# Softmax reciprocals kept in PSUM, one small subtraction moved to GpSimd, and a new order of the pieces on four engines

## The chip, the cores and the metric

One Trainium2 chip, eight cores, one program on all of them. Each core works on its own part of the tokens and no core waits for another. The metric is device time in microseconds (us) of the slowest of the eight cores. PE is TensorE (matmuls), DVE VectorE, ACT ScalarE, POOL GpSimd, SP SyncE, which here only issues transfers.

## The reference

Two blocks, each followed by a residual and a layer norm. The first is a small attention (16 heads of 8). The second, which takes nearly all of the time, is six layers of local attention and a gated feed-forward:

```python
for i in range(DEPTH):                                   # 6 layers, 16 heads of 64, windows of 32
    q, k, v = split(shift_tokens(x) @ Wqkv[i])
    q, k = l2norm(q) * q_scale, l2norm(k) * k_scale      # then rotary with a scale
    p = softmax(mask(q @ k.T * 8))                       # own window and the one before it
    x = (p @ v) @ Wo[i] + x
    xn = layernorm(shift_tokens(x)) * g + b
    a, gate = split(xn @ W1[i] + b1)
    x = (a * gelu(gate)) @ W2[i] + b2 + x
```

## The kernel before

Each core holds 384 tokens as three chunks of 128. The work of a layer is cut into units: a unit is one chunk times four heads (two pairs), so there are 12 units in a layer and 72 in all. Float32 precision is reached in bf16 by splitting a word into a high part and a low part: `lower_...` pieces subtract the high part and keep the rest.

A unit n goes through these pieces: `project` (queries and keys, 0 and 1) and `values` on PE; `squared` on ACT and its `lower_squares` on POOL; `products` on DVE (rotary: cosine part `rsum`, sine part `rsin`); a transfer that crosses lanes, and `add` on POOL; `sum_squares` on PE; `floor_squares` on DVE, `log_norms` and `norms` on ACT (the reciprocal norms `rn`), `lower_norms` (`rn_lo`, 128x4), `spread_norms` on PE, which spreads them over the keys' columns, `normalise_keys` on DVE; `scores` on PE; `find_peaks` and `shift` on DVE; `exponents` on ACT, which also sums; `invert_sums`, `divide`, `lower_probs`, `turn` (a transpose) on DVE; `mix` in two halves on PE; `keep_heads` on ACT and DVE.

The feed-forward of chunk m runs in between, a piece at a time: `out_project` 0 to 3, `residual`, `ln_centre`, `ln_square`, `ln_var`, `ln_log`, `ln_rstd`, `ln_scale`, `ln_shift`, `up` (gate half), `gates` on ACT with a table load before and after it, `up` (other half), `hidden`, `down`, `next_x`. One chunk's pieces come once in four units.

The order is written out by hand. Every engine has its own loop over the same `step` and, inside it, a list of lines `unit(step, lead, piece)` or `chunk(step, since, piece)`; the line does the piece for unit `step + lead`, or for the chunk that ended `since` steps ago. An engine works its list strictly in that order and waits at semaphores. A piece later in the list, or of a smaller lead, thus comes later on its engine. What stands in which PSUM bank also sets waits: bank 3 (`B_S`) and bank 4 hold the scores in columns 0 to 127, bank 2 (`B_NORM`) holds both the sums of squares and the spread norms, so that `sum_squares` of a unit waits for `normalise_keys` of the unit before it.

Of the kernel before, what the change touches and what calls it, by code (L numbers as in the profile page):

```python
# [17 lines left out]
ALU = mybir.AluOpType  # L18
# [3 lines left out]
P = 128  # L22
# [40 lines left out]
UNITS = DEPTH * LAYER_UNITS  # L63
# [57 lines left out]
def build(nc, ins, out):  # L121
    with ExitStack() as ctx:
        def sb(name, shape, dt=F32):
            return ctx.enter_context(nc.sbuf_tensor(name, shape, dt))
# [54 lines left out]
        total = sb("total", [P, R3, 4])  # L179
        rtotal = sb("rtotal", [P, R2, 4])  # L180
        pn = sb("pn", [P, R2, COLS])
        pT = sb("pT", [P, R3, COLS])
        V_RING, BEFORE_RING = 4, 2 * QUADS
        v_own = sb("v_own", [P, V_RING, COLS])
        v_before = sb("v_before", [P, BEFORE_RING, COLS])
# [264 lines left out]
        def _(pe):  # L450
# [195 lines left out]
            def scores(n):  # L646
# [112 lines left out]
            for step in STEPS:  # L759
                fill(step)  # L760
                first_last_norm(step, 1, z_variance)
                unit(step, -3, mix, 1)
                chunk(step, 3, ln_var)
                early_chunk(step, 4, up, 0, f_gate, f_up)
                unit(step, 1, values)
                chunk(step, 2, out_project, 2)
                chunk(step, 1, out_project, 0)
                norm_a(tick(step))
                first_last_norm(step, 0, z_centre)
                unit(step, 2, sum_squares)  # L770
                unit(step, 3, project, 1)
# [3 lines left out]
                chunk(step, 2, out_project, 3)  # L775
                unit(step, -2, mix, 0)
                early_chunk(step, 3, up, 1, f_xn, f_gates)
                fill(step)
                fill(step)
                unit(step, 1, scores)  # L780
                chunk(step, 2, ln_centre)
                unit(step, 2, spread_norms)
                fill(step)
# [14 lines left out]
        def _(act):  # L798
# [177 lines left out]

            for step in STEPS:
                first_last_norm(step, 1, z_square)
                chunk(step, 3, ln_square)
                unit(step, -3, keep_heads)  # L980
# [3 lines left out]
                norm_a(tick(step))  # L984
                unit(step, 2, log_norms)
                unit(step, 3, squared, 1)
                unit(step, 2, norms)
                unit(step, 3, squared, 0)
                first_last_norm(step, 2, z_rstds)
                chunk(step, 4, next_tokens)  # L990
                next_rotary(step + 1, 4)
                early_chunk(step, 3, table, GELU)
                early_chunk(step, 3, gates)
                early_chunk(step, 3, table, LN_EXP)
                unit(step, 0, exponents)
            table(LAST_FF, GELU)
# [9 lines left out]
        def _(dve):  # L1006
# [216 lines left out]

            for step in STEPS:
                unit(step, 2, floor_squares)
                unit(step, -2, turn)
                chunk(step, 3, ln_scale)
                unit(step, -1, invert_sums)
                chunk(step, 3, ln_shift)
                unit(step, 0, shift)  # L1230
                norm_a(tick(step))
                unit(step, -1, divide)
                early_chunk(step, 4, next_x)
                chunk(step, 2, residual)
                unit(step, 2, lower_norms)
                unit(step, 3, products, 1, 1)
                unit(step, 3, products, 0, 1)
                unit(step, 3, products, 0, 0)
                unit(step, -1, lower_probs)
                unit(step, 3, products, 1, 0)  # L1240
                unit(step, 2, normalise_keys)
                unit(step, 1, find_peaks)
                unit(step, -2, keep_heads)
                first_last_norm(step, 3, z_scale)
                early_chunk(step, 3, hidden)
            hidden(LAST_FF - 1)
# [7 lines left out]
        def _(pool):  # L1254
# [15 lines left out]
            def add(n, c):  # L1270
                pool.wait_ge(cosined[c], n + 1)
                pool.wait_ge(lanes_crossed[n % R4], 32 * (n // R4 + 1))
                l, s, qd = place(n)
                u = unused(l, s)
                pool.tensor_tensor(pairs_of(rsum[:, n % R4, c, :])[:, :, u:], pairs_of(rsum[:, n % R4, c, :])[:, :, u:],  # L1275
                                   pairs_of(crossed[:, n % R4, c, :])[:, :, u:], ALU.add).then_inc(rotsum[c], 1)

            def lower_values(n):
# [38 lines left out]
            for step in STEPS:  # L1317
                unit(step, 1, add, 0)
                next_weights(step - 1, 1)
                first_norm(tick(step), 6, lower_x)  # L1320
                chunk(step, 3, z_add)
                unit(step, 3, lower_squares, 1)
                unit(step, 2, add, 1)
                chunk(step, 4, next_tokens)
                unit(step, 3, lower_squares, 0)
                unit(step, 1, lower_values)
# [63 lines left out]
```

## Time and profile before

| what | before |
|---|---|
| median of 3 runs | 437.41 us (437.3 to 439.11) |
| the profiled execution | 438.56 us |
| its span on the slowest core (core 0) | 436.8 us |
| spans of the eight cores | 430.2 to 436.8 us |
| first and last `find_peaks` (start) | 48.6 and 410.4 us |

The span is from the first to the last instruction of a core. The profiled execution's time is 1.76 us more than the longest span, and 1.15 us more than the median of the runs. Between the first and the last `find_peaks` the kernel is in its regular part: 72 units, one after the other, 5.1 us apart. Before it stands the first block, behind it the feed-forward of the last chunks and the last layer norm.

### The profile page before, as it was taken

The numbers are of one execution on the slowest core, as the hardware profiler recorded it, in microseconds if no ns is written. First come the engines' busy times: TensorE is split into PE (matmuls) and PEld (weight loads), VectorE is DVE, ScalarE is ACT, GpSimd is POOL, SyncE is SP. The second block draws the span as 40 slices with busy tenths as digits, with TensorE's granted clock in tenths as the row PEclk, the third lists the DMA queues.
The fourth block names the chain that finished last, engine by engine and source line by source line (L and its number), as shares of the span: only waits on it lengthen the run. The fifth ranks groups of instructions, "written<-read, shape, count | busy, mean of one in ns | idle before, by whom it ended". The sixth has DMA issues, their size and how long they took to land.

```text
span 436.8 us, 23117 instructions; the slowest of 8 cores (430.2 to 436.8 us)
## 1 busy us (share of the span) xinstructions
PE 391.0 (90%) x8769; PEld 315.6 (72%) x8785; DVE 391.0 (90%) x1223; ACT 323.9 (74%) x1278; POOL 294.3 (67%) x441
## 2 busy tenths in 40 slices
PE   8887889999989999989898989999998989889786
PEld 3665656777877788768787877787777877677575
DVE  4775799999999779999999999999999999999823
ACT  3573576788788758788879797878888787868625
POOL 0474888885779666588795878875887957576300
PEclk9996999999999569999999999999999999999969
DMA  7700353343544313433434433344433432122100
GB/s 205 237 2 26 104 140 114 112 130 110 149 115 116 125 60 130 130 121 114 134 114 136 130 107 120 111 136 146 129 113 114 133 108 90 61 82 78 43 2 18
DMA packets 36108, 47.46 MB, mean 109 GB/s; under 512 B 6688, under 2 KB 24992, under 8 KB 36000
## 3 DMA queue, kind: packets, MB, share of 16 engines
q1 hardware_dynamic: 35424, 45.64, 34.0%
q8 instruction: 72, 1.18, 1.2%
q10 hardware_dynamic: 576, 0.35, 0.3%
q14 instruction: 36, 0.29, 0.3%
HBM read 18.24 MB, written 0.20 MB: 42 GB/s over the span
## 4 chain that ended last, share of the span: by engine, by line
DVE 52%; PE 18%; issue 17%; ACT 7%; DMA 3%; DVEq 1%; POOL 0%; SPq 0%; ACTq 0%; POOLq 0%
DVE rsin L1116 7%; DVE rsum L1116 7%; DVE pn L1165 6%; DVE peak L1144 4%; DVE keys L1134 4%; DVE pT L1172 4%; DVE rn_lo L1127 3%; DVE pn L1159 3%; DVE heads L1182 3%; PE PS L695 3%; DMA crossed<-rsin 3%; DVE hid L1206 3%; DVE sh L1150 2%; PE PS L715 2%; DVE sumsq_sb L1121 2%
## 5 line engine op out<-in xcount | busy, mean ns | idle before, releaser
L1267 POOL TENSOR_TENSOR sq_lo<-sq 128x256 bf16<-128x256 f32 (+1 forms) x144 | 92.9, 645 | 83.2 <-ACT sq L883 82.3
L1275 POOL TENSOR_TENSOR rsum<-rsum,crossed 128x256 f32<-128x256 f32 (+1 forms) x144 | 108.6, 754 | 11.2 <-DMA crossed<-rsin 9.5
L908 ACT ACTIVATE pe<-sh,rn 128x64 f32<-128x64 f32 x288 | 96.3, 337 | 3.3 <-DVE sh L1150 2.8
L695 PE MATMUL PS<-pT,v_before 32*128 32x64 bf16 x1584 | 65.2, 192 | 4.7 <-DVE pT L1172 3.1
L598 PE MATMUL PS<-xs,w_qkv 128*128 128x128 bf16 (+1 forms) x864 | 67.8, 220 | 0.8 <-ACT v_own L917 0.5
L695 PE MATMUL PS<-pT,v_own 32*128 32x64 bf16 x1584 | 63.8, 190 | 0.7 <-issue 0.7
L883 ACT ACTIVATE sq<-PS 128x256 f32<-128x256 f32 (+1 forms) x144 | 51.7, 360 | 13.2 <-PE PS L598 12.7
L695 PEld LDWEIGHTS PS<-pT,v_before 32*128 32x128 bf16 x1584 | 43.8, 94 | 21.5 <-DVE pT L1172 6.8
L1116 DVE TENSOR_TENSOR rsum<-PS,rot 128x256 f32<-128x256 f32 (+1 forms) x144 | 56.1, 392 | 0.0
L598 PEld LDWEIGHTS PS<-xs,w_qkv 128*128 128x128 bf16 x864 | 53.7, 100 | 2.9 <-issue 1.4
L908 ACT ACTIVATION_READ_ACCUMULATOR pe<-sh,rn 128x1 f32 x288 | 54.4, 189 | 0.0
L1116 DVE TENSOR_TENSOR rsin<-PS,rot 128x256 f32<-128x256 f32 (+1 forms) x144 | 51.0, 392 | 2.9 <-ACT sq L883 2.9
L715 PE MATMUL PS<-heads,wo 128*128 128x128 f32 (+1 forms) x288 | 47.2, 290 | 0.5 <-DVE heads L1182 0.5
L1281 POOL TENSOR_TENSOR v_own<-v_own 128x256 bf16<-128x256 f32 x72 | 46.9, 651 | 0.0
L695 PEld LDWEIGHTS PS<-pT,v_own 32*128 32x128 bf16 x1584 | 45.5, 94 | 0.8 <-issue 0.8
L954 ACT ACT_TABLE_LOAD x34 | 43.6, 1283 | 0.6
L611 PE MATMUL PS<-w_qkv,xs 128*128 128x256 bf16 x216 | 37.4, 282 | 5.7 <-DVE rsum L1116 4.2
L1159 DVE TENSOR_TENSOR pn<-pe,rtotal 128x256 f32<-128x256 f32 x72 | 42.4, 589 | 0.0
L927 ACT ACTIVATE heads<-PS 64x64 f32<-64x64 f32 (+1 forms) x96 | 26.7, 303 | 20.6 <-PE PS L695 20.1
L1260 POOL TENSOR_TENSOR w_qkv<-w_qkv 128x384 bf16<-128x384 f32 x48 | 41.5, 867 | 0.0
L1165 DVE TENSOR_TENSOR pn<-pn 128x256 bf16<-128x256 f32 x72 | 41.3, 573 | 0.1
L715 PEld LDWEIGHTS PS<-heads,wo 128*128 128x128 f32 x288 | 39.6, 200 | 1.5 <-issue 0.7
(129 smaller groups left out, 915.0 us busy)
## 6 DMA issues: line engine op xcount, KB each, us to landing
crossed<-rsin SPq DMA_DIRECT2D x144, 128.0 KB, 2.4
w_qkv<-in_w_qkv SPq DMA_DIRECT2D x48, 192.0 KB, 2.9
v_before<-v_own SPq DMA_DIRECT2D x72, 96.0 KB, 2.1
w<-in_w SPq DMA_DIRECT2D x18, 192.0 KB, 2.7
wo<-in_wo SPq DMA_DIRECT2D x12, 256.0 KB, 3.2
v_before<-v_own SPq DMA_DIRECT2D x48, 32.0 KB, 1.9
rot<-in_rot SPq DMA_DIRECT2D x1, 768.0 KB, 6.4
wq_a_sb<-in_wq_a ACTq DMA_DIRECT2D x1, 256.0 KB, 4.0
```

Of the source, the lines that this page charges most:

```text
L598: last = pe.matmul(PS[:, B_PROJ + c, j * P + u:(j + 1) * P], part(w_qkv[:, l % 2, 2 * qd + j, c * P:(c + 1) * P], a), part(xs[:, tokens(s) ...
L695: last = pe.matmul(out[:, g, j, half], v[side][k, j * P:(j + 1) * P, a], p[k, j, side, b], start=(side == 0 and i == 0), stop=(side == 1 a ...
L715: last = pe.matmul(PS[:, f_bank(m), columns(s, F_MIX)], wo[:, l % 2, hp, :], heads[:, hp, rest(s)], start=(hp == 0), stop=(hp == PAIRS - 1))
L883: act.activation(pairs_of(sq[:, n % R3, c, :])[:, :, u:], pairs_of(PS[:, B_PROJ + c, 0:COLS])[:, :, u:], ACT.Square).then_inc(squares[c], 1)
L908: last = act.activation(pe_[:, n % R3, cols], sh[:, n % R3, cols], ACT.Exp, scale=rn[:, n % R4, 2 * j + h:2 * j + h + 1], accum_out=total[ ...
L954: act.preload_act_table_set(name)
L1116: dve.tensor_tensor(pairs_of(out[:, n % R4, c, :])[:, :, u:], pairs_of(PS[:, B_PROJ + c, 0:COLS])[:, :, u:], table, ALU.mult).then_inc((co ...
L1159: dve.tensor_tensor(by_head(pn[:, n % R2, :]), by_head(pe_[:, n % R3, :]), rtotal[:, n % R2, :].unsqueeze(2).to_broadcast([P, 4, 2 * WIN]) ...
L1165: dve.tensor_tensor(part(words, LOW), words, part(words, HIGH), ALU.subtract).then_inc(probs, 1)
L1267: pool.tensor_tensor(pairs_of(sq_lo[:, n % R3, c, :])[:, :, u:], pairs_of(words)[:, :, u:], pairs_of(part(words, HIGH))[:, :, u:], ALU.sub ...
L1275: pool.tensor_tensor(pairs_of(rsum[:, n % R4, c, :])[:, :, u:], pairs_of(rsum[:, n % R4, c, :])[:, :, u:], pairs_of(crossed[:, n % R4, c, ...
L1281: pool.tensor_tensor(part(words, LOW), words, part(words, HIGH), ALU.subtract).then_inc(v_parts, 1)
```

## The change

Three edits. First, the reciprocal of the softmax sums no longer goes to its own SBUF tile `rtotal`, but to four columns of PSUM bank 3, beside the scores, and `divide` reads it there. Since PE writes that bank, two waits are added: `scores(n)` waits for `divide(n - 2)`, and `invert_sums(n)` waits until `scores(n + 1)` is done. Second, `lower_norms` goes from DVE to POOL. Third, the lists of all four engines are made anew; the number of all other pieces is unchanged.

```diff
-        rtotal = sb("rtotal", [P, R2, 4])
+        SUMS_LAG = 1
+        SUMS = slice(COLS, COLS + 4)
...
             def scores(n):
...
+                if n > SUMS_LAG:
+                    pe.wait_ge(normed, n - SUMS_LAG)
...
-            def lower_norms(n):
-                dve.wait_ge(rnorm, n + 1)
-                if n >= R4:
-                    dve.wait_ge(spread_norm, n - R4 + 1)
-                dve.tensor_tensor(rn_lo[:, n % R4, :], rn[:, n % R4, 4:8], part(rn[:, n % R4, 4:8], HIGH), ALU.subtract).then_inc(rn_parts, 1)
...
             def invert_sums(n):
                 dve.wait_ge(exps, n + 1)
-                dve.reciprocal(rtotal[:, n % R2, :], total[:, n % R3, :]).then_inc(recips, 1)
+                dve.wait_ge(scored, min(n + SUMS_LAG + 1, UNITS))
+                dve.reciprocal(PS[:, B_S, SUMS], total[:, n % R3, :]).then_inc(recips, 1)
 
             def divide(n):
                 dve.wait_ge(recips, n + 1)
                 dve.tensor_tensor(by_head(pn[:, n % R2, :]), by_head(pe_[:, n % R3, :]),
-                                  rtotal[:, n % R2, :].unsqueeze(2).to_broadcast([P, 4, 2 * WIN]), ALU.mult).then_inc(normed, 1)
+                                  PS[:, B_S, SUMS].unsqueeze(2).to_broadcast([P, 4, 2 * WIN]), ALU.mult).then_inc(normed, 1)
...
+            def lower_norms(n):
+                pool.wait_ge(rnorm, n + 1)
...
+                pool.tensor_tensor(rn_lo[:, n % R4, :], rn[:, n % R4, 4:8], part(rn[:, n % R4, 4:8], HIGH), ALU.subtract).then_inc(rn_parts, 1)
```

What the new lists do is seen in the instructions. DVE before, one step from `floor_squares` to `keep_heads` in the step behind a gate (`rn_lo` is `lower_norms`, `pn<-pe,rtotal` is `divide`, `rtotal<-total` is `invert_sums`, `sh` is `shift`, `pT<-pn` is `turn`):

```order
L1121 TENSOR_SCALAR sumsq_sb<-PS 128x8
L1172 STREAM_TRANSPOSE pT<-pn 128x256
L1155 RECIPROCAL rtotal<-total 128x4
L1150 TENSOR_TENSOR sh<-PS,peak 128x256
L1159 TENSOR_TENSOR pn<-pe,rtotal 128x256
L1217 SCALAR_TENSOR_TENSOR x<-PS,vec,xm 128x96
L1127 TENSOR_TENSOR rn_lo<-rn 128x4
L1116 TENSOR_TENSOR rsin<-PS,rot 128x256 x2
L1116 TENSOR_TENSOR rsum<-PS,rot 128x256
L1165 TENSOR_TENSOR pn<-pn 128x256
L1116 TENSOR_TENSOR rsum<-PS,rot 128x256
L1134 TENSOR_TENSOR keys<-rsum,PS 128x2x128
```

DVE with the change, the same place:

```order
L1205 SCALAR_TENSOR_TENSOR hid<-PS,vec,gate 128x96 x3
L1171 STREAM_TRANSPOSE pT<-pn 128x256
L1154 RECIPROCAL PS<-total 128x4
L1148 TENSOR_TENSOR sh<-PS,peak 128x256
L1125 TENSOR_SCALAR sumsq_sb<-PS 128x8
L1158 TENSOR_TENSOR pn<-pe,PS 128x256
L1216 SCALAR_TENSOR_TENSOR x<-PS,vec,xm 128x96
L1120 TENSOR_TENSOR rsin<-PS,rot 128x256
L1164 TENSOR_TENSOR pn<-pn 128x256
L1120 TENSOR_TENSOR rsin<-PS,rot 128x256
L1120 TENSOR_TENSOR rsum<-PS,rot 128x256
L1142 TENSOR_REDUCE peak<-PS 128x4
```

`rn_lo` is gone from the list; the reciprocal and the shift stand ahead of `floor_squares` instead of behind it, the transpose at the end of the step instead of near its start, and `find_peaks` (`peak<-PS`) has come ahead of `normalise_keys`.

ACT with the change, from the squares of the step ahead of a gate to the heads behind it (`sq` is `squared`, `rn` is `norms`, `gate` is `gates`, `pe,total` is `exponents`):

```order
L887 ACTIVATE sq<-PS 128x256
L892 ACTIVATE lognorm_sb<-sumsq_sb 128x8
L887 ACTIVATE sq<-PS 128x256
L900 ACTIVATE rn<-lognorm_sb 128x8
L958 ACT_TABLE_LOAD
L954 ACTIVATE gate<-PS,vec 128x96 x3
L958 ACT_TABLE_LOAD
L912 ACTIVATE pe,total<-sh,rn 128x64 x4
L931 ACTIVATE heads<-PS 64x2x2x64
```

Before, the first of the two `sq` rows stood between `rn` and the table load; otherwise the table loads, the gate and the exponents follow each other as before. POOL with the change, one step (`w_qkv` is the split of a weight of the next layer, `rsum` is `add`):

```order
L1265 TENSOR_TENSOR sq_lo<-sq 128x256
L1285 TENSOR_TENSOR v_own<-v_own 128x256
L1273 TENSOR_TENSOR rsum<-rsum,crossed 128x256
L1258 TENSOR_TENSOR w_qkv<-w_qkv 128x384
L1265 TENSOR_TENSOR sq_lo<-sq 128x256
L1280 TENSOR_TENSOR rn_lo<-rn 128x4
L1273 TENSOR_TENSOR rsum<-rsum,crossed 128x256
```

The new `rn_lo` stands behind `sq_lo` of the next unit, and that behind the weight's split; the rest of the step has the same six pieces as before.

## Rows read from the trace of the kernel before

**Rows 1.** The page: busy time of each engine

```profile
PE 391.0 (90%) x8769; PEld 315.6 (72%) x8785; DVE 391.0 (90%) x1223; ACT 323.9 (74%) x1278; POOL 294.3 (67%) x441
```

**Rows 2.** Busy time by stretch (stretch, its us, busy and instructions of each engine, clock)

```profile
48.60:410.40 361.80, 332.25 (x8075) 272.74 (x8081) 349.01 (x1116) 288.88 (x1191) 270.94 (x410) 0.98 0.38 116
184.00:244.00 60.00, 55.23 (x1392) 45.60 (x1391) 59.07 (x193) 49.92 (x206) 47.63 (x73) 1.00 0.41 125
```

**Rows 3.** Waits from 64 to 390 us (us in total, times, longest)

```profile
POOL sq_lo L1267 <- ACT sq L883: 72.3, 51, 3.8
...
DVE sumsq_sb L1121 <- PE PS L628: 2.7, 4, 1.3
```

**Rows 4.** Cores: span and mean granted clock

```profile
core 0: 436.8 us, clock 0.965
...
core 3: 430.2 us, clock 0.982
```

**Rows 5.** Groups of instructions by line (busy us, mean ns, idle before)

```profile
L1159 DVE TENSOR_TENSOR pn<-pe,rtotal 128x256 f32<-128x256 f32 x72 | 42.4, 589 | 0.0
...
L1127 DVE TENSOR_TENSOR rn_lo<-rn 128x4 bf16<-128x4 f32 x72 | 32.9, 457 | 1.0 <-ACT rn L896 1.0
...
L1155 DVE RECIPROCAL rtotal<-total 128x4 f32<-128x4 f32 x72 | 10.4, 145 | 0.4 <-ACT pe L908 0.4
```

**Rows 6.** Single lines: ns of one, least/median/most

```profile
L1159 DVE TENSOR_TENSOR pn<-pe,rtotal x72: 409/500/943, 53.5 to 415.5; 128x256 f32<-128x256 f32 x72
...
L1127 DVE TENSOR_TENSOR rn_lo<-rn x72: 147/460/691, 42.2 to 405.7; 128x4 bf16<-128x4 f32 x72
...
L1134 DVE TENSOR_TENSOR keys<-rsum,PS x72: 336/405/422, 44.6 to 407.1; 128x256 f32<-128x256 f32 x52, 128x192 f32<-128x192 f32 x20
```

**Rows 7.** DVE in order of time, steps 201 to 222 us (start, us)

```profile
201.12 0.17 DVE L1121 TENSOR_SCALAR sumsq_sb<-PS 128x8 f32<-128x8 f32 x1
...
201.61 0.39 DVE L1150 TENSOR_TENSOR sh<-PS,peak 128x256 f32<-128x256 f32 x1
201.92 0.50 DVE L1159 TENSOR_TENSOR pn<-pe,rtotal 128x256 f32<-128x256 f32 x1
202.34 0.57 DVE L1127 TENSOR_TENSOR rn_lo<-rn 128x4 bf16<-128x4 f32 x1
202.83 0.74 DVE L1116 TENSOR_TENSOR rsin<-PS,rot 128x256 f32<-128x256 f32 x2
...
205.92 0.17 DVE L1121 TENSOR_SCALAR sumsq_sb<-PS 128x8 f32<-128x8 f32 x1
...
211.08 0.17 DVE L1121 TENSOR_SCALAR sumsq_sb<-PS 128x8 f32<-128x8 f32 x1
...
217.00 0.16 DVE L1121 TENSOR_SCALAR sumsq_sb<-PS 128x8 f32<-128x8 f32 x1
```

**Rows 8.** ACT in order of time, the step with a gate

```profile
211.28 0.21 ACT L888 ACTIVATE lognorm_sb<-sumsq_sb 128x8 f32<-128x8 f32 x1 [0.62 <-DVE sumsq_sb L1121]
...
211.76 0.38 ACT L883 ACTIVATE sq<-PS 128x256 f32<-128x256 f32 x1
212.15 1.28 ACT L954 ACT_TABLE_LOAD   x1
...
216.81 0.19 ACT L908 ACTIVATION_READ_ACCUMULATOR pe<-sh,rn 128x1 f32 x1
```

**Rows 9.** Two lines of POOL: ns of one, least/median/most

```profile
L1260 POOL TENSOR_TENSOR w_qkv<-w_qkv x48: 822/827/1302, 18.8 to 342.3; 128x384 bf16<-128x384 f32 x48
...
L1281 POOL TENSOR_TENSOR v_own<-v_own x72: 606/612/799, 48.3 to 408.2; 128x256 bf16<-128x256 f32 x72
```

**Rows 10.** PE in order of time: scores, then the spread of norms

```profile
202.45 0.28 PE L657 MATMUL PS<-mask_sb,ident_b_sb 128*128 128x128 bf16 x2
...
203.05 0.25 PE L641 MATMUL PS<-ident_b_sb,rn 128*64 128x128 bf16 x2
...
203.39 0.26 PE L695 MATMUL PS<-pT,v_before 32*128 32x64 bf16 x6
```

More of the change, by code:

```diff
@@ L761, in _ @@
                 first_last_norm(step, 1, z_variance)
-                unit(step, -3, mix, 1)
+                unit(step, -3, mix, 0)
+                early_chunk(step, 4, up, 1, f_xn, f_gates)
+                unit(step, 0, scores)
+                chunk(step, 3, ln_centre)
+                fill(step)
+                unit(step, -3, mix, 1)
+                unit(step, 1, spread_norms)
+                early_chunk(step, 4, up, 0, f_gate, f_up)
+                first_last_norm(step, 0, z_centre)
+                chunk(step, 1, out_project, 0)
+                norm_a(tick(step))
                 chunk(step, 3, ln_var)
-                early_chunk(step, 4, up, 0, f_gate, f_up)
                 unit(step, 1, values)
                 chunk(step, 2, out_project, 2)
-                chunk(step, 1, out_project, 0)
-                norm_a(tick(step))
-                first_last_norm(step, 0, z_centre)
+                fill(step)
+                unit(step, 3, project, 1)
                 unit(step, 2, sum_squares)
-                unit(step, 3, project, 1)
+                chunk(step, 2, out_project, 3)
                 chunk(step, 1, out_project, 1)
@@ L774, in _ @@
                 unit(step, 3, project, 0)
[L775 to L782, printed above, removed]
                 fill(step)
@@ L977, in _ @@
             for step in STEPS:
+                chunk(step, 5, next_tokens)
+                early_chunk(step, 4, table, GELU)
+                early_chunk(step, 4, gates)
+                early_chunk(step, 4, table, LN_EXP)
                 first_last_norm(step, 1, z_square)
+                unit(step, -1, exponents)
                 chunk(step, 3, ln_square)
+                norm_a(tick(step))
                 unit(step, -3, keep_heads)
@@ L983, in _ @@
                 chunk(step, 3, ln_rstd)
-                norm_a(tick(step))
+                unit(step, 3, squared, 1)
+                next_rotary(step + 1, 4)
+                first_last_norm(step, 2, z_rstds)
                 unit(step, 2, log_norms)
-                unit(step, 3, squared, 1)
+                unit(step, 3, squared, 0)
                 unit(step, 2, norms)
[L988 to L995, printed above, removed]
             table(LAST_FF, GELU)
@@ L1224, in _ @@
             for step in STEPS:
+                unit(step, -1, invert_sums)
+                norm_a(tick(step))
+                unit(step, 0, shift)
                 unit(step, 2, floor_squares)
-                unit(step, -2, turn)
                 chunk(step, 3, ln_scale)
-                unit(step, -1, invert_sums)
                 chunk(step, 3, ln_shift)
-                unit(step, 0, shift)
-                norm_a(tick(step))
                 unit(step, -1, divide)
                 early_chunk(step, 4, next_x)
+                unit(step, 3, products, 1, 1)
                 chunk(step, 2, residual)
-                unit(step, 2, lower_norms)
-                unit(step, 3, products, 1, 1)
+                unit(step, -1, lower_probs)
                 unit(step, 3, products, 0, 1)
                 unit(step, 3, products, 0, 0)
-                unit(step, -1, lower_probs)
+                unit(step, 1, find_peaks)
                 unit(step, 3, products, 1, 0)
+                unit(step, -2, keep_heads)
                 unit(step, 2, normalise_keys)
-                unit(step, 1, find_peaks)
-                unit(step, -2, keep_heads)
+                early_chunk(step, 3, hidden)
                 first_last_norm(step, 3, z_scale)
-                early_chunk(step, 3, hidden)
+                unit(step, -1, turn)
             hidden(LAST_FF - 1)
@@ L1276, in add @@
                                    pairs_of(crossed[:, n % R4, c, :])[:, :, u:], ALU.add).then_inc(rotsum[c], 1)
+            def lower_norms(n):
+                pool.wait_ge(rnorm, n + 1)
+                if n >= R4:
+                    pool.wait_ge(spread_norm, n - R4 + 1)
+                pool.tensor_tensor(rn_lo[:, n % R4, :], rn[:, n % R4, 4:8], part(rn[:, n % R4, 4:8], HIGH), ALU.subtract).then_inc(rn_parts, 1)
             def lower_values(n):
@@ L1317, in _ @@
             for step in STEPS:
+                unit(step, 2, lower_squares, 0)
+                chunk(step, 5, next_tokens)
+                unit(step, 0, lower_values)
                 unit(step, 1, add, 0)
-                next_weights(step - 1, 1)
-                first_norm(tick(step), 6, lower_x)
+                next_weights(step - 2, 1)
                 chunk(step, 3, z_add)
                 unit(step, 3, lower_squares, 1)
+                first_norm(tick(step), 6, lower_x)
+                unit(step, 2, lower_norms)
                 unit(step, 2, add, 1)
-                chunk(step, 4, next_tokens)
-                unit(step, 3, lower_squares, 0)
-                unit(step, 1, lower_values)
 def laid_out(i):
```

## The prediction

> **What bounds the kernel now.** I read the page's busy line first [rows 1]: PE and DVE are both busy for 391.0 us of 436.8, so the page alone cannot say which of them sets the pace. The table by stretch can. Between the first and the last `find_peaks` lie 361.8 us, 83% of the span, and in a stretch of them at full clock (184 to 244 us) DVE is busy for 59.07 of 60 us, PE for 55.23, ACT for 49.92 and POOL for 47.63 [rows 2]. The list of waits agrees: in 64 to 390 us DVE's longest total wait is 2.7 us, whereas POOL waits 72.3 us for ACT's squares [rows 3]. So in the regular part DVE is the bound, with PE close behind: PE has 361.8 - 332.25 = 29.55 us without work there, DVE only 12.8. Last, the cores: core 0 ends 6.6 us after core 3 with a lower mean clock, 0.965 against 0.982 [rows 4]. The metric is of the slowest core; I assume that such a loss stays.
>
> **What the change takes from DVE.** Two instructions per unit, 72 units.
>
> `lower_norms` leaves DVE. It works on 4 columns, yet takes 457 ns in the mean [rows 5], between 147 and 691 [rows 6]; an instruction of 8 columns, `sumsq_sb`, takes 0.17 us [rows 7]. So most of it is waiting inside the instruction; POOL is the engine that works on SBUF beside it, and I take that as the reason without being able to show it. Instructions overlap a little: this one runs 0.57 us, but the next starts 0.49 us after it [rows 7], so I take 0.08 off the mean: 0.38 x 72 = 27 us. Bounds: 0.147 x 72 = 11 us, if the wait inside it moves to its neighbour, and 0.457 x 72 = 33.
>
> `divide` now reads one operand from PSUM. With two SBUF operands it takes 589 ns in the mean [rows 5], least 409, median 500, most 943 [rows 6]. `keys<-rsum,PS` is the same operation on the same shape with one SBUF and one PSUM operand, and never takes more than 422 [rows 6]; `shift`, a PSUM and an SBUF operand broadcast, takes 0.39 us [rows 7]. No row shows a broadcast from PSUM; I take the nearest, 0.405: (0.589 - 0.405) x 72 = 13 us. Bounds: nothing, if a broadcast from PSUM is slow, to 13.
>
> Here a rule speaks against the edit. [Rows 6] show that a PSUM operand costs nothing: 409 ns for the least disturbed SBUF form, 405 for the median of the PSUM form. The Trainium skill (VectorE: DVE Perf Modes, section on the TRN2 errata) gives VectorE 58 fixed cycles from SBUF and 120 from PSUM at 0.96 GHz; by it, an estimate, the PSUM form is 65 ns longer, 4.7 us in 72 units, and this edit would bring 8 us rather than 13. The trace of this kernel shows no such step.
>
> `invert_sums` writes to PSUM instead of SBUF. It takes 145 ns [rows 5]; the other few-column instruction that touches PSUM, `sumsq_sb`, takes 0.17 [rows 7]. That bounds the cost at 0.025 x 72 = 2 us, and from below at nothing. I take nothing.
>
> DVE is thus relieved of 27 + 13 = 40 us (11 to 46), 0.56 us of a step.
>
> **What the change gives to POOL.** 72 instructions of 128x4. POOL takes 827 ns for 384 columns and 612 for 256 [rows 9], 0.215 us per 128 columns; carried down to 4 columns that is 0.19 us (estimate from these two rows), 14 us in all, against 72.3 us of waiting [rows 3] and fewer collisions with DVE. Hidden, but no longer on an engine where nothing is queued ahead: see the third rival.
>
> **What the new waits cost.** `scores(n)` waits for `divide(n - 2)`. Behind it on PE stand the second half of `mix`, `spread_norms`, `values` and the rest of PE's step; for it waits `find_peaks(n)`. In the new DVE list, between that `divide` and that `find_peaks` stand two `rsin`, one `rsum` and `lower_probs`. In the old trace a pair of `rsin` runs 0.74 us [rows 7], one `rsum` is half of it, and `lower_probs`, a form like `divide`, is at least 0.41 [rows 6]: less 0.08 of overlap for each, 1.3 us. `scores` takes 203.05 - 202.45 = 0.60 us on PE [rows 10]. With 0.1 for each of two hand-overs (an estimate, from the 0.2 between the starts of `sumsq_sb` and its logarithm, 0.17 of which is work [rows 7, 8]) 0.5 us are in hand, enough if PE stands ready. I take nothing here. `invert_sums(n)` waits for `scores(n + 1)`, done nearly a step before; nothing.
>
> **What the new order gives back.** The gate. On ACT, the two table loads, the gate and the exponents stand in one row, and DVE's `invert_sums` waits for their end. Today a step with a gate runs as follows [rows 7, 8]: `floor_squares` at 211.08, the logarithm of it at 211.28, a further `squared` at 211.76 to 212.15, then the table, and the exponents end at 217.00. DVE meanwhile has 5.92 us of work (211.08 to 217.00) and does not wait; its waits at the reciprocal are 0.4 us in the whole run [rows 5]. With the change that `squared` stands ahead of the logarithm, so exponents end 5.92 - 0.39 = 5.53 us after `floor_squares` begins. But in DVE's list the reciprocal and the shift now stand ahead of `floor_squares`: 0.31 for the shift (201.61 to 201.92 [rows 7]) and about 0.1 for the reciprocal. From one reciprocal to the next, the step with a gate can't be shorter than 5.53 + 0.41 + 0.05 for the hand-over = 6.0 us, while DVE's work in it shrinks to 5.92 - 0.56 = 5.36. So 0.64 us is given back, in the 16 chunks whose gate is in the loop (all but the last two): 10 us. Bounds: 0, if PE's earlier projections let ACT start early, to 20, if `squared` or `gates` waits for PE.
>
> The other steps: DVE had 4.80 us (201.12 to 205.92 [rows 7]), and comes to 4.80 - 0.56 = 4.24. PE's mean work in a step is 55.23/60 of 5.0 = 4.6 us ([rows 2]; some 12 steps in the 60 us), a gate's step with `up` and `down` having more of it and the others less. The two engines now stand within a few tenths, and each waits for the other's hand-overs: PE for `divide`, `keys` and `rsum`, DVE for `scores`, `spread_norms` and `mix`. I take 0.1 us for each of the 56 steps without a gate, 6 us; bounds 0 and 0.36, where PE's mean work sets the step, 20 us.
>
> **Sum.** 438.56 - 40 + 10 + 6 = 414.6 us for a profiled execution; the median of the runs stands 1.15 lower, at 413.4. I forecast **413 us**. Start and end of the kernel (48.6 and 26.4 us) are chains of single pieces in which order matters little; I take no change.
>
> **The rivals.**
>
> PE becomes the bound and nothing else binds. DVE's 40 us all go, the gate's wait is hidden, and PE's 29.55 us without work [rows 2] vanish: 438.56 - 29.55 - 1.15 = 408, and down to 398, as a busy PE still counts fill time. For it: DVE has hardly a wait today. Against: the gate's row on ACT.
>
> Only the instruction is moved, not the time. If the wait inside `rn_lo` passes to `lower_probs`, which still has two SBUF operands, DVE is relieved of 11 + 13 = 24 us less 16 given back: 429. For it: POOL works as much as before. Against: `divide` then no longer competes either.
>
> Slower: `lower_norms` on POOL sits in a ring that closes once in each step: `floor_squares`, logarithm and `norms`, `lower_norms`, `spread_norms`, `normalise_keys`, `sum_squares`, `floor_squares`. On POOL the weight's split (0.83) and `sq_lo` (0.61, the size of `v_own`) [rows 9] can stand ahead. The ring without a queue: 0.2 + 0.5 to the end of `norms` [rows 8], 0.19, 0.34 of spread [rows 10], 0.4 of keys [rows 6], turn, reciprocal and shift with 0.8, five hand-overs of 0.1: 2.9 us. With 1.44 us in front it is 4.4, about a step. It decides from 2.1 us on, when an `add` (of the size of `v_own`, 0.61) is in front as well: then a step of 5.1 and, with the gates' 10 us, 438 + 10 = 448. Against: POOL is idle for a fifth of the time, which lets it run ahead.
>
> No change: an engine's waits eat the whole 40 us; the same ring at about 5.0.
>
> **How the numbers follow.** The forecast's case (408 to 424) has 0.55, PE as the bound (398 to 408) 0.15, the small gain (424 to 435) 0.13, no change 0.06, slower 0.11. Within 0.5%, what a measurement of this kernel can tell from no change, is 435.2 to 439.6. Faster: 0.83; same 0.06; slower 0.11. The range that leaves out no more than 0.2 is 400 to 434; that of the likeliest case alone 408 to 424.
>
> **What would show it.** Right: `divide` at 0.39 to 0.43 us, never above 0.5; no `rn_lo` on DVE and 0.15 to 0.25 us on POOL; DVE busy for about 350 us with new waits, the longest at the reciprocal, for ACT's exponents, about 0.6 us each and 16 times; steps without a gate near 4.35 us. Wrong: `lower_probs` above 0.6 us in the mean, waits of PE's `spread_norms` for POOL in most steps, `find_peaks` waiting for `scores`, or a PE whose clock falls more often.

## The result, and the profile after

The changed kernel takes 420.48 us (median of 4 runs, 418.71 to 422.91) against 437.36 (435.49 to 439.11) for the kernel before beside it: ratio 0.9625, 95% interval 0.9587 to 0.9662, or 16.9 us less. The forecast was 413 with a range of 400 to 434: the side and the range hold, but of the 24 us forecast 17 came.

In some executions some pairs of cores ran a long stretch at a granted clock of 0.81, which goes with about 10 us more for the changed kernel and about 5 for the kernel before, so where kernels of different runs are compared I give the median span of the cores with a mean clock of 0.975 or more ("full clock") and of those at 0.905 to 0.925 ("lowered clock") apart.

The page of the changed kernel (core 6, span 416.9 us, the execution 418.71), its busy line, which answers to [rows 1], and the chain that ended last:

```profile
PE 383.0 (92%) x8769; PEld 314.0 (75%) x8785; DVE 358.3 (86%) x1151; ACT 325.5 (78%) x1278; POOL 290.2 (70%) x513
...
PE 59%; ACT 24%; issue 6%; DVE 4%; DMA 2%; SPq 2%; POOL 1%; ACTq 0%; DVEq 0%; POOLq 0%
```

The same lines of the kernel before: the busy line is [rows 1], and its chain, which was not among the rows, read:

```profile
DVE 52%; PE 18%; issue 17%; ACT 7%; DMA 3%; DVEq 1%; POOL 0%; SPq 0%; ACTq 0%; POOLq 0%
```

The bound has changed hands: DVE carried half of the chain and now carries 4% of it; PE and ACT carry 83%. Busy time by stretch, from the first to the last `find_peaks` and in 60 us at full clock, which answers to [rows 2] (same columns):

```profile
46.50:389.40 342.90, 324.69 (x8082) 271.58 (x8090) 317.68 (x1047) 290.58 (x1192) 267.44 (x482) 1.00 0.41 122
184.00:244.00 60.00, 56.77 (x1416) 48.08 (x1416) 55.81 (x186) 51.91 (x212) 46.61 (x84) 1.00 0.44 129
```

The regular part is 18.9 us shorter (361.8 to 342.9). DVE is busy for 31.3 us less in it, and without work for 25.2 us instead of 12.8. PE goes from 29.55 us without work to 18.2 and is busy for 94.7% of the part. The longest waits of 64 to 375 us, which answer to [rows 3] (us in total, times, longest):

```profile
POOL sq_lo L1265 <- ACT sq L887: 43.7, 33, 3.2
ACT sq L887 <- PE PS L599: 20.0, 57, 1.0
POOL rn_lo L1280 <- ACT rn L900: 15.1, 34, 1.2
...
PE PS L599 <- ACT v_own L921: 7.3, 15, 0.7
DVE PS L1154 <- ACT pe L912: 7.1, 15, 0.7
...
DVE peak L1142 <- PE PS L668: 2.3, 9, 0.6
```

ACT now waits 20 us for PE's projections, and DVE's longest wait is at the reciprocal (`PS L1154`), 15 times, for the exponents. The wait that the change adds, `scores` for `divide`, is not in the list; `find_peaks` waits for `scores` now, 2.3 us in all. The groups of the lines touched, which answer to [rows 5]; `lower_probs`, which the change leaves alone, is the last:

```profile
L1158 DVE TENSOR_TENSOR pn<-pe,PS 128x256 f32<-128x256 f32 x72 | 29.4, 409 | 0.0
...
L1154 DVE RECIPROCAL PS<-total 128x4 f32<-128x4 f32 x72 | 11.3, 156 | 7.5 <-ACT pe L912 7.5
...
L1164 DVE TENSOR_TENSOR pn<-pn 128x256 bf16<-128x256 f32 x72 | 41.0, 570 | 0.1
```

And `divide` and `lower_norms` as single lines (least/median/most), which answer to [rows 6]:

```profile
L1158 DVE TENSOR_TENSOR pn<-pe,PS x72: 404/410/421, 52.3 to 394.3; 128x256 f32<-128x256 f32 x72
...
L1280 POOL TENSOR_TENSOR rn_lo<-rn x72: 196/202/390, 40.8 to 385.2; 128x4 bf16<-128x4 f32 x72
```

`divide` has lost nearly all its spread: 409 to 943 ns before, 404 to 421 now. Five reciprocals of DVE in order of time show the steps, as [rows 7] did:

```profile
183.46 0.18 DVE L1154 RECIPROCAL PS<-total 128x4 f32<-128x4 f32 x1 [0.35 <-ACT pe L912]
...
187.81 0.15 DVE L1154 RECIPROCAL PS<-total 128x4 f32<-128x4 f32 x1
...
192.21 0.15 DVE L1154 RECIPROCAL PS<-total 128x4 f32<-128x4 f32 x1
...
196.71 0.15 DVE L1154 RECIPROCAL PS<-total 128x4 f32<-128x4 f32 x1
...
203.01 0.19 DVE L1154 RECIPROCAL PS<-total 128x4 f32<-128x4 f32 x1 [0.39 <-ACT pe L912]
```

Three steps without a gate (light steps, from here on) take 4.35, 4.40 and 4.50 us, the step with one 6.30. The chain in the same stretch says what sets them (start, us, what):

```profile
180.69 1.28 ACT L958
...
182.24 1.18 ACT pe L912 x7
183.42 0.27 ACT heads L931 x2
183.69 0.28 ACT v_own L921
...
184.10 0.51 PE PS L599 x6
184.61 0.46 PE PS L699 x12
...
196.52 0.34 PE PS L599 x6
197.08 0.53 PE PS L599 x6
...
198.13 1.28 ACT L958
...
199.67 0.57 ACT gate L954 x2
200.25 1.28 ACT L958
201.80 1.18 ACT pe L912 x7
```

From 184.10 to 197.6 the chain is PE's matmuls without a break, three steps long; then comes ACT's row of table load, gate, table load and exponents up to 203.5, and PE takes over again. DVE does not appear.

One stretch is not all of them. From the start of one `floor_squares` to the next, as the prediction read its steps [rows 7], the 16 steps with a gate took 6.03 us in the mean before and 6.42 now; the 55 light ones took 4.79 and 4.36 (medians of the seven cores at full clock in each profiled execution). So the light steps became shorter, and those with a gate longer.

### The profile page after: what moved, and what is told of

Read it like the earlier page. It is cut to its first block, busy times and chain, and to the rows that moved or that the text cites. A ratio compares the mean times of both kernels' runs of the same rounds, so it can differ in the third digit from the quotient of the medians.

```text
span 416.9 us, 23259 instructions; the slowest of 8 cores (412.7 to 416.9 us)
## 1 busy us (share of the span) xinstructions
PE 383.0 (92%) x8769; PEld 314.0 (75%) x8785; DVE 358.3 (86%) x1151; ACT 325.5 (78%) x1278; POOL 290.2 (70%) x513
## 4 chain that ended last, share of the span: by engine, by line
PE 59%; ACT 24%; issue 6%; DVE 4%; DMA 2%; SPq 2%; POOL 1%; ACTq 0%; DVEq 0%; POOLq 0%
PE PS L699 12%; ACT L958 10%; PE PS L719 10%; PE PS L599 10%; ACT pe L912 5%; PE PS L668 5%; PE PS L612 4%; PE PS L642 4%; ACT gate L954 3%; PE PS L661 3%; PE PS L455 2%; DMA crossed<-rsin 2%; PE PS L729 2%; PE PS L735 2%; PE PS L627 1%
## 5 line engine op out<-in xcount | busy, mean ns | idle before, releaser
L1265 POOL TENSOR_TENSOR sq_lo<-sq 128x256 bf16<-128x256 f32 (+1 forms) x144 | 88.2, 613 | 51.1 <-ACT sq L887 51.1
L1273 POOL TENSOR_TENSOR rsum<-rsum,crossed 128x256 f32<-128x256 f32 (+1 forms) x144 | 99.8, 693 | 11.3 <-DMA crossed<-rsin 11.0
L599 PE MATMUL PS<-xs,w_qkv 128*128 128x128 bf16 (+1 forms) x864 | 71.0, 216 | 9.4 <-ACT v_own L921 7.7
L887 ACT ACTIVATE sq<-PS 128x256 f32<-128x256 f32 (+1 forms) x144 | 52.6, 365 | 23.3 <-PE PS L599 21.9
L599 PEld LDWEIGHTS PS<-xs,w_qkv 128*128 128x128 bf16 x864 | 57.5, 99 | 16.7 <-issue 11.8
L1120 DVE TENSOR_TENSOR rsin<-PS,rot 128x256 f32<-128x256 f32 (+1 forms) x144 | 57.1, 397 | 4.8 <-ACT sq L887 4.0
L719 PE MATMUL PS<-heads,wo 128*128 128x128 f32 (+1 forms) x288 | 49.4, 297 | 0.6 <-issue 0.6
L1285 POOL TENSOR_TENSOR v_own<-v_own 128x256 bf16<-128x256 f32 x72 | 44.6, 620 | 0.2 <-ACT v_own L921 0.2
L1181 DVE TENSOR_SCALAR heads<-PS 64x64 f32<-64x64 f32 (+1 forms) x96 | 31.0, 343 | 9.7 <-PE PS L699 7.8
L921 ACT ACTIVATE v_own<-PS 128x256 f32<-128x256 f32 x72 | 27.3, 379 | 11.9 <-PE PS L612 11.0
```

The source lines that it names most:

```text
L599: last = pe.matmul(PS[:, B_PROJ + c, j * P + u:(j + 1) * P], part(w_qkv[:, l % 2, 2 * qd + j, c * P:(c + 1) * P], a), part(xs[:, tokens(s) ...
L719: last = pe.matmul(PS[:, f_bank(m), columns(s, F_MIX)], wo[:, l % 2, hp, :], heads[:, hp, rest(s)], start=(hp == 0), stop=(hp == PAIRS - 1))
L887: act.activation(pairs_of(sq[:, n % R3, c, :])[:, :, u:], pairs_of(PS[:, B_PROJ + c, 0:COLS])[:, :, u:], ACT.Square).then_inc(squares[c], 1)
L1120: dve.tensor_tensor(pairs_of(out[:, n % R4, c, :])[:, :, u:], pairs_of(PS[:, B_PROJ + c, 0:COLS])[:, :, u:], table, ALU.mult).then_inc((co ...
L1265: pool.tensor_tensor(pairs_of(sq_lo[:, n % R3, c, :])[:, :, u:], pairs_of(words)[:, :, u:], pairs_of(part(words, HIGH))[:, :, u:], ALU.sub ...
L1285: pool.tensor_tensor(part(words, LOW), words, part(words, HIGH), ALU.subtract).then_inc(v_parts, 1)
```

## The experiments

Theory P (saturation): the two edits relieve DVE by what they take away, but after some 17 us of it PE in the light steps, and ACT's row in the step with a gate, set the pace; what comes on top is worth nothing. Theory D (shares): each edit, and the order, brings a share of its own, and the missing 7 us were lost in one of them, the order above all. Medians of the spans of all cores, with the number of core executions in brackets; repeats of a kernel are counted with it:

| kernel | full clock | lowered clock |
|---|---|---|
| before | 432.4 (104) | 437.0 (122) |
| changed kernel | 415.3 (78) | 425.3 (32) |
| psum_only | none | 427.4 (30) |
| pool_only | 416.5 (29) | 423.6 (42) |
| both_old_order | 414.5 (2) | 424.9 (29) |
| new_order_only | none | 444.2 (30) |
| new_order_sbuf_sums | 419.7 (12) | 426.6 (18) |
| new_order_norms_dve | 434.1 (50) | 440.0 (28) |
| no_gate_tables | 403.1 (17) | 415.1 (11) |
| mix_less | 405.2 (19) | 413.9 (8) |
| table_early | 415.9 (34) | 426.9 (19) |

The same by kind of step (`floor_squares` to `floor_squares`, us, mean of the 16 and of the 55; median of the cores at full clock in the profiled execution, their number in brackets):

| kernel | step with a gate | light step |
|---|---|---|
| before (7) | 6.03 | 4.79 |
| changed kernel (7) | 6.42 | 4.36 |
| pool_only, in its repeat pool_again (4) | 5.61 | 4.59 |
| new_order_sbuf_sums (3) | 6.49 | 4.43 |
| new_order_norms_dve (6) | 6.34 | 4.71 |
| no_gate_tables (5) | 5.66 | 4.36 |
| mix_less (8) | 6.42 | 4.19 |
| table_early (3) | 6.42 | 4.38 |

How a lowered clock looks, in one core of pool_only, two stretches of 20 us (columns as in [rows 2]):

```profile
80.00:100.00 20.00, 19.82 (x475) 16.27 (x476) 17.95 (x56) 16.19 (x66) 16.39 (x28) 0.81 0.36 114
200.00:220.00 20.00, 19.18 (x521) 16.17 (x520) 19.30 (x63) 17.22 (x73) 18.37 (x31) 1.00 0.42 132
```

At 0.81 PE is busy nearly throughout and gets 475 matmuls done instead of 521; DVE gets 56 instructions done instead of 63. A mean of 0.81 is neither of the two levels, but a little over half way from 1.2 to 2.4 GHz (0.5 and 1.0 on this scale).

### The two edits and the order, one at a time

**psum_only**: the kernel before with the sums in PSUM and the two waits.

```diff
...
+                if n > SUMS_LAG:
+
+                    pe.wait_ge(normed, n - SUMS_LAG)
...
-                dve.reciprocal(rtotal[:, n % R2, :], total[:, n % R3, :]).then_inc(recips, 1)
+                dve.wait_ge(scored, min(n + SUMS_LAG + 1, UNITS))
+                dve.reciprocal(PS[:, B_S, SUMS], total[:, n % R3, :]).then_inc(recips, 1)
...
-                                  rtotal[:, n % R2, :].unsqueeze(2).to_broadcast([P, 4, 2 * WIN]), ALU.mult).then_inc(normed, 1)
+                                  PS[:, B_S, SUMS].unsqueeze(2).to_broadcast([P, 4, 2 * WIN]), ALU.mult).then_inc(normed, 1)
```

> The old order with one edit: reciprocals in PSUM, with the two new waits. Theory A (DVE is the bound and each edit takes its own time off it): divide falls from 589 to about 410 ns, 13 us of DVE's time, of which 8 to 13 us arrive: 425 to 430 us. Theory B (the edits bring nothing without the new order, which is made for the new waits): scores waits for divide in most steps, 434 us or more.

433.36 us, ratio 0.9808 (0.9741 to 0.9876). At lowered clock, which all its cores had, it is 9.6 us faster than before (437.0 to 427.4). Its groups:

```profile
L1164 DVE TENSOR_TENSOR pn<-pe,PS 128x256 f32<-128x256 f32 x72 | 29.4, 408 | 0.0
L1131 DVE TENSOR_TENSOR rn_lo<-rn 128x4 bf16<-128x4 f32 x72 | 27.5, 382 | 1.2 <-ACT rn L900 1.2
```

The run time lies between the two theories (425 to 430, and 434 or more), but on slowed cores; against the kernel before at the same clock the edit brings by itself what theory A forecast (8 to 13 us). `rn_lo`, still on DVE, becomes shorter too (457 to 382).

**pool_only**: the kernel before with `lower_norms` on POOL.

```diff
-                unit(step, 2, lower_norms)
                 unit(step, 3, products, 1, 1)
...
                 unit(step, 3, lower_squares, 1)
+                unit(step, 2, lower_norms)
                 unit(step, 2, add, 1)
```

> The old order with the other edit: lower_norms on POOL, behind lower_squares of the next unit and ahead of add. Theory A: 27 us leave DVE, of which 15 to 25 arrive: 412 to 423 us. Theory B: lower_norms on POOL is late for spread_norms, PE waits for POOL in most steps, 430 us or more. A third reading, that the wait inside rn_lo moves to lower_probs and divide: both get longer by together 0.2 us or more, 427 to 432 us.

427.12 us, ratio 0.9685 (0.964 to 0.9731). At full clock 416.5, which is 15.9 us under the kernel before and 1.2 over the changed kernel; at lowered clock it is 1.7 under the changed kernel. This one move of 72 small instructions brings nearly all of the gain. By its run time alone the third reading (427 to 432) would fit too, but its sign is missing: `lower_probs` and `divide` did not grow (573 and 589 ns before).

```profile
L1159 DVE TENSOR_TENSOR pn<-pn 128x256 bf16<-128x256 f32 x72 | 41.4, 575 | 0.1
L1153 DVE TENSOR_TENSOR pn<-pe,rtotal 128x256 f32<-128x256 f32 x72 | 38.1, 530 | 0.0
```

**both_old_order**: the two diffs above together, in the old lists.

> The old order with both edits. Theory A: the sum of the two single edits, up to where PE becomes the bound: 408 to 416 us. Theory B: much of the gain needs the new order, 428 us or more.

429.87 us, ratio 0.9758 (0.9698 to 0.9818); 424.9 at lowered clock against 425.3 for the changed kernel. Theory A's sum of the two edits (408 to 416) did not come. The run time lies where theory B had it, but not for its reason: with both edits the new order is worth nothing in total, and behind pool_only the sums in PSUM bring nothing either in the old order. That total hides two changes. At lowered clock this kernel's steps take 5.55 us with a gate and 4.77 without; in the changed kernel (two cores of after_again) they take 6.44 and 4.54. The new order takes about 0.2 us from each of 55 light steps, some 13 us, and adds 0.9 to each of 16 steps with a gate, some 14.

**new_order_only**: the new lists, the sums in SBUF, `lower_norms` on DVE behind `lower_probs`.

```diff
                 unit(step, -1, lower_probs)
+                unit(step, 2, lower_norms)
                 unit(step, 3, products, 0, 1)
...
                 first_norm(tick(step), 6, lower_x)
-                unit(step, 2, lower_norms)
                 unit(step, 2, add, 1)
```

> The new lists of all four engines, but the sums in SBUF, without the new waits, and lower_norms on DVE (behind lower_probs). Theory A: DVE has its old work again and stays the bound; the order alone brings at most 5 us, 432 to 442. Theory B: the order alone brings most of the 17 us, 420 to 428.

449.06 us, ratio 1.0188 (1.0121 to 1.0254): slower, by 7.2 us at lowered clock, and slower than either theory had it. Without the two edits the order alone loses. Shares cannot simply be added.

### Taking one edit back out of the changed kernel

**after_again** is the changed kernel once more, for the comparison on this chip.

> The changed kernel itself, to stand beside the three others on one chip. 0.9625 of the kernel before was measured for it; on a chip on which the clock granted to PE is 0.81 in a long stretch, as in the four runs so far, a kernel bound by PE loses more than the kernel before, and the ratio is 0.97 to 0.98; if DVE were its bound, it stays at 0.96.

430.22 us, ratio 0.9743 (0.9661 to 0.9825), with lowered clocks on some cores.

**new_order_sbuf_sums**: the changed kernel with the sums in SBUF again (the diff of psum_only, backwards).

> The changed kernel with the reciprocals back in SBUF and without the two new waits; lower_norms stays on POOL, all lists stay new. Theory P (PE and, at each gate, ACT are now the bound, DVE has time to spare): divide takes its 0.5 to 0.6 us again, 13 us of DVE's time, but the time grows by 4 us at most against the changed kernel. Theory D (DVE is still the bound): 9 to 13 us more.

432.19 us; by cores 419.7 at full clock, 4.4 over the changed kernel, and 1.3 at lowered clock. `divide` is at 521 ns in the mean again, 112 more than in the changed kernel; of these 8 us in 72 units about half arrives at full clock, where P had 4 at most and D 9 or more.

**new_order_norms_dve**: the changed kernel with `lower_norms` back on DVE (the diff of new_order_only, the sums left in PSUM).

> The changed kernel with lower_norms back on DVE, behind lower_probs; reciprocals stay in PSUM, all lists stay new. Theory P: 27 us come back on DVE, 12 or so of which its idle time takes, and the wait of spread_norms grows: 10 to 18 us more than the changed kernel. Theory D: 25 us or more.

442.68 us, ratio 1.0051 (1.001 to 1.0092): all of the gain is gone. At full clock 434.1, so the move to POOL is worth 18.8 us in this order, a little over P's 10 to 18 and under D's 25; all of it lies in the light steps (4.71 against 4.36). The row of the instruction on DVE:

```profile
L1131 DVE TENSOR_TENSOR rn_lo<-rn 128x4 bf16<-128x4 f32 x72 | 37.4, 519 | 1.3 <-ACT rn L900 1.0
```

519 ns for 4 columns, against 382 in psum_only and 457 before [rows 5]: how long it takes depends on its place, and on DVE it is dear in each.

### Relieving the engines that P names

**no_gate_tables**: ACT's 34 table loads are gone, and the gate uses Exp in place of Gelu, so that its numbers are others.

```diff
-                    last = act.activation(gate_of(m)[:, c, columns(s)], PS[:, f_bank(m), columns(s, c * P)], ACT.Gelu, bias=vec[:, l, b:b + 1])
+                    last = act.activation(gate_of(m)[:, c, columns(s)], PS[:, f_bank(m), columns(s, c * P)], ACT.Exp, bias=vec[:, l, b:b + 1])
...
-                act.preload_act_table_set(name)
+                pass
```

> The changed kernel without the two table loads at each gate, and with Exp in place of Gelu, so that the gate's numbers are others: 34 table loads of 1.28 us, 44 us, leave ACT. Theory P: the waits of invert_sums for ACT (7.5 us) and of PE for ACT behind a gate (8 us) go, 10 to 16 us less than the changed kernel, and the step with a gate falls from 6.3 to about 5.4 us. If ACT's row at the gate is covered by other work: less than 4 us.

417.26 us; 403.1 at full clock, 12.2 us under the changed kernel. Its regular part, and the row of its reciprocal:

```profile
48.69:377.63 328.94, 321.42 (x8081) 271.11 (x8089) 313.37 (x1046) 252.17 (x1159) 267.17 (x482) 1.00 0.42 127
```

```profile
L1154 DVE RECIPROCAL PS<-total 128x4 f32<-128x4 f32 x72 | 10.7, 149 | 0.0
```

38 us less busy time on ACT than in the changed kernel and no wait at the reciprocal any more: of these 38 us 12 arrive. They arrive in the steps with a gate (6.42 to 5.66 us), while the light steps stay at 4.36: ACT's row set the first and not the second. What binds next is PE, busy for 97.7%, with DVE close behind; the chain of this core has 54% on PE and 29% on DVE:

```profile
PE 54%; DVE 29%; issue 10%; ACT 3%; DMA 2%; DVEq 1%; ACTq 0%; POOL 0%; SPq 0%; POOLq 0%
```

**mix_less**: `mix` leaves out one of its three partial products, so that its sums are less exact.

```diff
-                        for i, (a, b) in enumerate(PARTS):
+                        for i, (a, b) in enumerate(PARTS[:2]):
...
-                                                 start=(side == 0 and i == 0), stop=(side == 1 and i == 2))
+                                                 start=(side == 0 and i == 0), stop=(side == 1 and i == 1))
```

> The changed kernel without one of the three partial products in mix (low part of the values times high part of the probabilities), so that its sums are less exact: 16 of 48 small matmuls of a unit go, 0.31 of 0.92 us, 22 us of PE in all. Theory P: PE sets the pace in three of four steps, so 10 to 17 us go. Theory D: PE's work is hidden behind DVE, 0 to 4 us.

414.87 us, ratio 0.9401 (0.9334 to 0.9468); 405.2 at full clock, 10.1 us under the changed kernel. In the chain above, `mix` is two pieces of 0.46 us in a step; a third of that in 72 units is 22 us (PE's busy time falls by 12.5). Its regular part, and two of its waits from 64 to 365 us:

```profile
49.32:383.76 334.44, 312.23 (x7089) 254.32 (x7089) 312.17 (x1046) 288.25 (x1191) 267.25 (x482) 1.00 0.41 124
```

```profile
PE PS L599 <- ACT v_own L921: 8.4, 16, 0.7
DVE PS L1154 <- ACT pe L912: 8.0, 15, 0.7
```

PE's relief pays in the light steps (4.36 to 4.19 us), as P has it; the steps with a gate stay at 6.42, and their waits too (8.0 against 7.1 us at the reciprocal). DVE, which does the same instructions as in the changed kernel, was not in the way: under a theory in which DVE's own work is the bound this run gains next to nothing (0 to 4 us).

**table_early**: the table for the gate is loaded ahead of the last `squared` of the step before, behind `norms`, which also goes ahead of it.

```diff
                 chunk(step, 5, next_tokens)
-                early_chunk(step, 4, table, GELU)
                 early_chunk(step, 4, gates)
...
                 unit(step, 2, log_norms)
-                unit(step, 3, squared, 0)
                 unit(step, 2, norms)
+                early_chunk(step + 1, 4, table, GELU)
+                unit(step, 3, squared, 0)
```

> The changed kernel with a new order on ACT: norms ahead of the last squared of a step, and the first table load of a gate ahead of that squared too. In the chain that ended last the table waited for project, squared and norms, 0.4 us behind the logarithm. If ACT's row at the gate sets the step there, 3 to 6 us go in 16 gates; if PE or DVE does, nothing. Slower by up to 3 us if the late squared holds up rsin or sum_squares.

430.97 us, ratio 0.9796 (0.9726 to 0.9865); 415.9 at full clock against 415.3: no gain. Two of its waits from 64 to 365 us:

```profile
DVE rsin L1120 <- ACT sq L887: 6.6, 15, 1.0
...
DVE PS L1154 <- ACT pe L912: 1.7, 5, 0.3
```

The wait at the reciprocal went from 7.1 to 1.7 us, and 6.6 us of a new one stand at `rsin`, behind the `squared` that now comes after the load. The row is as long as before, since that `squared` now stands inside it: the exponents end 5.96 us behind `floor_squares` in the mean, 5.97 in the changed kernel. So only the place of the wait moved, and the run does not say what a shorter row would bring; no_gate_tables does.

**after_third** and **pool_again** repeat the changed kernel and pool_only side by side.

> The changed kernel, to stand beside the three others on one chip: 0.962 to 0.975 of the kernel before, by the clock that the chip grants. On cores whose clock is full: 413 to 416 us.

> The old order and the old place of the reciprocals, lower_norms on POOL: the same kernel as pool_only, now beside the changed kernel. Theory P (lower_norms off DVE is enough to make PE and the gate the bound, and neither the reciprocals in PSUM nor the new order add anything to it): within 0.7% of the changed kernel. Theory D (each edit and the order bring their share): 5 us or more above it.

427.04 us, ratio 0.962 (0.953 to 0.9711), and 427.17, ratio 0.9757 (0.9701 to 0.9813): 0.1 us apart in the medians. At full clock they are 1 us apart, which is small beside the 16 us that they share.

Theory D falls: the order has no share of its own (it loses 7 us without the edits and gains nothing with both), and PSUM's share shrinks from 9.6 us to between nothing and 4.4 once `lower_norms` is on POOL. Theory P holds for the changed kernel: mix_less shortens its light steps alone, no_gate_tables its steps with a gate alone. It does not explain all of the table. Three versions with `lower_norms` on POOL end within 2 us of each other at full clock (414.5, 415.3, 416.5; the fourth, new_order_sbuf_sums, at 419.7), but pool_only and the changed kernel get there by different steps (5.61 and 4.59 against 6.42 and 4.36), so that their nearness is two differences that cancel, and no common ceiling is shown by it. Why the light steps stay longer in the old order, with the same work on PE, is open. None of the kernels that do the whole computation beats the changed one by more than these medians can tell.

## Why the prediction was right, and where it was not

**The relief of DVE** was sized right. From the start of one instruction to the next on DVE, a step spent 0.523 us on `divide` and 0.361 on `rn_lo`, together 0.88 (180 to 380 us before); now it spends 0.329 and nothing (100 to 370 us). That is 0.56 us a step and 40 us in all, as forecast. DVE's busy time fell by only 31.3 us in the regular part (to 358.3 on the page, where about 350 was expected). Counted in the same way, from start to start without the idle time, the other lines took 8.3 us more there; it is spread over many of them, `f_rs` (2.0), `keys` (1.7), `rsum` and `find_peaks` together (1.6) and `shift` (1.5) the most, and the prediction had no term for it.

**Why `rn_lo` and `divide` were long.** The prediction took POOL as the reason without being able to show it; the trace of the kernel before shows it by timing. On its eight cores 63 of the 576 `rn_lo` take 146 to 160 ns, and each of the other 513 ends 15 to 26 ns behind the end of an instruction on POOL. In the step of [rows 7] `rn_lo` ends at 202.91, and on POOL stands

```profile
202.10 0.79 POOL L1267 TENSOR_TENSOR sq_lo<-sq 128x256 bf16<-128x256 f32 x1
```

which ends at 202.89. `divide` does the same: on core 0, 30 of its 72 take 409 to 424 ns, and the 42 longer ones all end 275 to 284 ns behind an instruction of POOL. With one operand in PSUM it never takes more than 421, though POOL is at work beside it in most units. So what the PSUM form saves is the wait for POOL. `lower_probs`, with two SBUF operands, keeps its wait in the changed kernel (570 ns in the mean, 428 at the least; each that takes more than 450 ends 289 to 319 ns behind an instruction of POOL). No run took POOL's work away; this rests on the times alone.

**The PSUM operand** has no price of its own here: `divide` takes 404 to 421 ns with one operand from PSUM; the least SBUF form took 409 [rows 6]. By the Trainium skill (VectorE: DVE Perf Modes, section on the TRN2 errata), 58 fixed cycles from SBUF and 120 from PSUM, some 65 ns (an estimate from that page) should have been added. The trace does not agree for this shape, and the measurement decides.

**POOL** takes `rn_lo` in 196 ns at the least, 202 in the median and 227 in the mean, for an estimate of 190. It waits 15.1 us for ACT's `rn` and holds up PE for 1.1 us at most (its weight loads and its matmuls together, once each). The ring on POOL, the slower rival, did not close. Nor did the wait inside `rn_lo` pass on: `lower_probs` went from 573 to 570 ns.

**The new waits** cost little: `scores` waiting for `divide` is in no list. `find_peaks` waiting for `scores`, which the prediction named as a sign of being wrong, is there with 2.3 us in all.

**The gate's term was mis-sized: 10 us forecast, about 15 measured.** The prediction let the exponents end 5.92 - 0.39 = 5.53 us behind `floor_squares`, as one `squared` leaves that row, and so had 6.0 us for the step. They end 5.92 us behind it in the median of 112 gates (5.72 to 6.27; the seven cores at full clock), where before it was 5.94: the row got hardly shorter. In the step shown above:

```profile
197.09 0.16 DVE L1125 TENSOR_SCALAR sumsq_sb<-PS 128x8 f32<-128x8 f32 x1
...
197.63 0.38 ACT L887 ACTIVATE sq<-PS 128x256 f32<-128x256 f32 x1
...
198.13 1.28 ACT L958 ACT_TABLE_LOAD   x1
...
202.79 0.19 ACT L912 ACTIVATION_READ_ACCUMULATOR pe<-sh,rn 128x1 f32 x1
```

One `squared` has gone ahead of the logarithm, but the other still stands between logarithm and `norms`, and it starts 0.54 us behind `floor_squares`, when PE's `project` is done, where before it started at 0.31 behind the one at 211.08 [rows 7]:

```profile
211.39 0.37 ACT L883 ACTIVATE sq<-PS 128x256 f32<-128x256 f32 x1
```

The table is loaded 1.04 us behind `floor_squares`, against 1.07 there [rows 8]. This is the case for which the prediction set the bound of 20 us ("if `squared` or `gates` waits for PE"). The step with a gate takes 6.42 us in the mean and not 6.0, 6.7 us in 16 of them. It even grew, from 6.03, while DVE has 0.56 us less to do in it: 0.95 each, 15 us given back. In the table above every kernel with the new lists and the table loads has that length (6.34 to 6.49), and none with the old lists (5.61 to 6.03), which fits the prediction's reason that the reciprocal and the shift now stand ahead of `floor_squares`. DVE's waits at the reciprocal are only 7.5 us of that, 0.47 each, so they are not its measure.

**The hand-overs**, 0.1 us for each of the 56 steps without a gate, held: those steps take 4.36 us in the mean for a forecast of 4.34, and give back 0.13 each, 7 us for 6. Mix_less shows that PE has its part in that, the mechanism of the rival in which PE becomes the bound; but that rival had the time of a kernel in which PE has no idle time at all (408 and down), and PE is busy for 94.7% of the regular part. 40 - 15 - 7 = 18 us, and by cores at full clock 17.1 came.

**The offset** of 1.15 us from profile to median was not a constant: the changed kernel's profiled execution is 1.8 us below its median, which is 3 of the 7 us that are missing on the median; the gate's step is about 5. Core 0's lower clock [rows 4], which the sum carried over, works the other way: it flattered the pair of profiles, 438.56 - 418.71 = 19.9 us against 17.1 by cores.

## What to carry to other kernels

Before you add up what a bound engine is relieved of, find what bounds each kind of step next, and price each kind by itself: here the light steps became shorter and the steps with a gate longer. Where a row of another engine bounds a step, ask what each piece that stays in the row waits for, and do not only take off the piece that leaves it. Two edits that each pay alone can be worth no more together. Look for instructions with few columns and long, scattered times on a full engine, and see whether they end when an instruction of another engine ends: moving one of 4 columns elsewhere was here worth more than a whole new order of the pieces. A reordering should be timed with and without the edits it is meant for, as it lost 7 us by itself and gained nothing with them, and by kind of step, as its gain in one was lost in the other.

## What the hardware showed that was not expected

A granted clock of 0.81 over long stretches in some pairs of cores, with different cores from one execution to the next: in pool_only cores 6 and 7 had it at 80 us, while cores 4 and 5 had 1.00. The changed kernel's cores at lowered clock are 10.0 us longer (415.3 to 425.3) and those of the kernel before 4.6 (432.4 to 437.0), which fits a kernel bound by PE beside one bound by DVE; part of a gain is lost on such a core.

A DVE instruction on 128x4 words in SBUF takes 371 to 537 ns in the mean of a core, in the kernels run here, and the same on POOL 199 to 288. In the kernel before it either takes 146 to 160 ns on DVE or ends 15 to 26 ns behind an instruction of POOL. A 128x256 instruction with two SBUF operands is held up in the same way (409 to 943 ns), and with one of them in PSUM it is not (404 to 421).
